# Four graph layers on one core: loads on two queues, closing rows in turns of eight, and scale and shift rows in PSUM

## What was changed

The first loads are divided: edges stay on the queue of SyncE, targets first and with a semaphore for each group; weights and rows go to the queue of ScalarE. The keys and targets of the sort are loaded here too. In the dense ends and three slot stages, scale and shift rows are copied to PSUM once and read from there. The closing stage of the last layer is written anew, in 25 turns of eight slots.

```diff
 @block.sync
-    sp.wait_ge(s_set, 6)
-    for buf, name in ((dsti, "dst"), (srcidx, "src"), (typi, "edge_type_8")): ...
...
+    sp.wait_ge(s_set, 3)
+    edge_list(s_dst, dsti, "dst")
+    ld(s_dst, previ[1:P, :], ...)
+    ld(s_dst, nexti[0:P - 1, :], ...)
+    sp.wait_ge(s_set, 4)
+    edge_list(s_typ, typi, "edge_type_8")
+    sp.wait_ge(s_set, 8)
+    for buf, name in ((weight, "edge_weight"), (srcidx, "src"), (keyi, "src"), (desti, "dst")):
+        edge_list(s_edge, buf, name)
 @block.scalar
+    def ld(dst, src, **kw):
+        act.dma_start(dst, src, **kw).then_inc(s_ld, 16)
...
 @block.vector
-    dve.wait_ge(s_ld, PREP_LOADS)
+    dve.wait_ge(s_dst, 64)
     ch.link(v.tensor_copy(d[:, :], dsti[:, 0:EPP]))
...
+    dve.wait_ge(s_typ, 32)
...
+    dve.wait_ge(s_ld, PREP_LOADS)
...
+    dve.wait_ge(s_edge, 128)
 # sort
-    dve.wait_ge(s_ld, 64)
 # r2_, r3_ to r5_, fin_: rows in PSUM
+    v.tensor_copy(gammarow, rows["L1_gnn_gamma1"][:, :]).then_inc(s_set, 1)
+    v.tensor_copy(betarow, rows["L1_gnn_beta1"][:, :]).then_inc(s_set, 1)
-    v.tensor_tensor(zs, zs, spread(rows["L1_gnn_beta1"], TN), ALU.add)
+    v.tensor_tensor(zs, zs, spread(betarow, TN), ALU.add)
```

More of the change, by code:

```diff
@@ L152, in gnn_kernel @@
             "L3_gnn_b2", "L3_gnn_gamma", "L3_gnn_beta", "L0_gnn_b_self")}
-        biases = {k: sb("bias_" + k, [1, TS, D]) for k in ("L1_gnn_b_l0", "L1_gnn_b_l1")}
+        biases = {k: sb("bias_" + k, [1, TS, D]) for k in ("L1_gnn_b_l0", "L1_gnn_b_l1", "L3_gnn_beta")}
+        lastbeta = biases["L3_gnn_beta"]
         same = sb("same", [P, TP])
@@ L248, in _ @@
[L248 to L268, removed]
+                    def ld(done, dst, src, **kw):
+                        sp.dma_start(dst, src, **kw).then_inc(done, 16)
+                    def edge_list(done, buf, name):
+                        ld(done, buf[0:P - 1, 0:EPP], a[name][0:(P - 1) * EPP].rearrange("(p t) -> p t", t=EPP))
+                        ld(done, buf[P - 1:P, 0:LASTN], a[name][(P - 1) * EPP:E].rearrange("(p t) -> p t", p=1))
@@ L293, in _ @@
                     pe.wait_ge(s_iota, 4)
+                    pe.wait_ge(s_bc, 1)
+                    for k in range(2):
+                        m = nc.tensor.matmul(psr[:, k, :], ones[:, :], dg[:, k, :], start=True, stop=True)
+                    m.then_inc(s_ends, 1)
                     pe.wait_ge(s_ld, PREP_LOADS)
@@ L297, in _ @@
                     m.then_inc(s_wt, 1)
+                    pe.wait_ge(s_cnt, 1)
+                    nc.tensor.matmul(psx[:, 0, :], mleft[:, :], fw[:, :, EPP - 1], start=True, stop=True)
+                    nc.tensor.matmul(psx[:, 1, :], mright[:, :], bw[:, :, 0], start=True, stop=True)
+                    nc.tensor.matmul(psx[:, 2, 0:1], mside[:, :], siderow[:, :], start=True, stop=True).then_inc(s_cross, 1)
                     pe.wait_ge(s_am, 1)
@@ L302, in _ @@
                     m.then_inc(s_wt, 1)
[L303 to L310, removed]
                 @block.scalar
                 def _(act):
+                    n = 0
+                    def ld(dst, src, **kw):
+                        nonlocal n
+                        act.dma_start(dst, src, **kw).then_inc(s_ld, 16)
+                        n += 1
+                    ld(wnat[:, 0, :], a["L0_gnn_W_self"])
+                    ld(wnat[:, 1:R + 1, :], a["L0_gnn_W_rel"].rearrange("r o f -> o r f"))
+                    for k, name in enumerate(("W_l0", "W_r0", "W_l1", "W_r1")):
+                        ld(wnat[:, R + 1 + k, :], a["L1_gnn_" + name])
+                    for k in range(2):
+                        ld(gatbias[:, k:k + 1], a[f"L3_gnn_b{k}"].unsqueeze(1), allow_slow_non_contiguous=True)
+                    for k in range(3):
+                        ld(wnat[:, R + 5 + k, :], a[f"L3_gnn_W{k}"])
+                        for l, name in enumerate(("a_src", "a_dst")):
+                            ld(avec[:, 2 * k + l:2 * k + l + 1], a[f"L3_gnn_{name}{k}"].rearrange("h c -> (h c)").unsqueeze(1), allow_slow_non_contiguous=True)
+                    for k, t in rows.items():
+                        ld(t[:, :], a[k].partition_broadcast(P))
+                    for k, t in biases.items():
+                        for j in range(TS):
+                            ld(t[0:1, j, :], a[k].rearrange("(a f) -> a f", a=1))
+                    assert 16 * n == PREP_LOADS
                     act.wait_ge(s_wt, 1)
@@ L411, in _ @@
                     dve.sem_inc(s_cnt, 1)
+                    dve.wait_ge(s_ld, PREP_LOADS)
+                    for k in range(2):
+                        for l in range(2):
+                            ch.mark(v.tensor_scalar(amat[:, k, l * H:(l + 1) * H], heads[:, :], avec[:, 2 * k + l:2 * k + l + 1], None, ALU.mult))
+                    ch.mark(v.tensor_copy(amat[:, 2, 0:1], avec[:, 4:5]))
+                    ch.link(v.tensor_copy(amat[:, 2, H:H + 1], avec[:, 5:6]))
+                    dve.sem_inc(s_am, 1)
                     dve.wait_ge(s_cross, 1)
@@ L659, in _ @@
                 def _(sp):
[L660 to L665, removed]
+                    sp.wait_ge(s_set, 1)
                     with sp.Fori(0, STEPS) as i:
@@ L1746, in _ @@
                         v.memset(acc[:, :, :], 0.0).then_inc(s_set, 1)
-                        dve.wait_ge(s_set, 1)
+                        v.tensor_copy(gammarow, rows["L1_gnn_gamma1"][:, :]).then_inc(s_set, 1)
+                        v.tensor_copy(betarow, rows["L1_gnn_beta1"][:, :]).then_inc(s_set, 1)
+                        dve.wait_ge(s_set, 3)
                         def edges(s):
@@ L2148, in _ @@
                             ch1, ch1b, ch2, ch2b = Chain(dve, s_ch1, TN + 4), Chain(dve, s_ch1b, 1), Chain(dve, s_ch2, TN + 6), Chain(dve, s_ch2b, 1)
+                            for i, k in enumerate(("L3_gnn_gamma", "L3_gnn_beta")):
+                                v.tensor_copy(psR[:, i, :], rows[k][:, :]).then_inc(s_rows, 1)
+                            dve.wait_ge(s_rows, 2)
                             def first_stats(s):
@@ L2272, in gnn_kernel, with turn_rows, tiles_put, ends_here @@
                 closing(rest_, c)
+            if k_ == 2:
+                c = ExitStack()
+                with c:
+                    cpre = pre + "t_"
+                    TL = 2 * TS
+                    TURNS = TP // TL
+                    GS = GSUM[k_]
+                    acc = sb(cpre + "acc", [P, 2 * TL, W], fp32, c)
+                    cap = sb(cpre + "cap", [P, W], fp32, c)
+                    own = [sb(cpre + f"own{i}", [P, TL, TW], fp32, c) for i in range(2)]
+                    x3in = [sb(cpre + f"x3_{i}", [P, TL, D], fp32, c) for i in range(2)]
+                    z = [sb(cpre + f"z{i}", [P, TL, D], fp32, c) for i in range(2)]
+                    res = [sb(cpre + f"res{i}", [P, TL, D], fp32, c) for i in range(2)]
+                    den = sb(cpre + "den", [P, TL], fp32, c)
+                    psU = [[pb(cpre + f"psU{i}_{q}", [P, TS, D], c) for q in range(2)] for i in range(2)]
+                    psCR = pb(cpre + "psCR", [P, W + D], c)
+                    psC, gammarow = psCR[:, 0:W], psCR[:, W:W + D]
+                    loaded = names(cpre, c, "own_loaded0", "own_loaded1")
+                    x3_loaded = names(cpre, c, "x3_loaded0", "x3_loaded1")
+                    kept = names(cpre, c, "sums_kept0", "sums_kept1")
+                    put = names(cpre, c, "rows_put0", "rows_put1")
+                    rest_ = names(cpre, c, "edge_weighted", "sum_ready", "with_own", "divisor", "chain1", "chain1b", "chain2", "chain2b", "var1", "std1", "norm1", "normalized",
+                                  "scaled", "residual_placed", "added", "var2", "std2", "norm2", "result_ready", "carry_ready", "cleared")
+                    (s_wtd, s_sum, s_with, s_den, s_ch1, s_ch1b, s_ch2, s_ch2b, s_var1, s_std1, s_norm1, s_app1, s_scaled, s_x3, s_added,
+                     s_var2, s_std2, s_norm2, s_res, s_carry, s_set) = rest_
+                    leads[0] += 16
+                    def turn_rows(t, n):
+                        base = t.shape[0] - NSLOT if t.shape[0] > NPAD else 0
+                        return t[base:base + NSLOT, :].rearrange("(p t) f -> p t f", p=P)[:, bass.ds(n * TL, TL), :]
+                    def tiles_put(n):
+                        return min(TL, SIDE + 1 - n * TL)
+                    def ends_here(s):
+                        return isinstance(s.n, int) and s.n == TURNS - 1
+                    with nc.Block() as block:
+                        @block.sync
+                        def _(sp):
+                            def load(s):
+                                wait(sp, s_with, free(s, TL))
+                                sp.dma_start(own[s.par][:, :, :], turn_rows(table, s.n)).then_inc(loaded[s.par], 16)
+                            def load_x3(s):
+                                wait(sp, s_x3, free(s, 1))
```

(164 more changed lines are left out.)

148 lines of the change are left out of this document (42 added, 106 removed).

## What the kernel has to compute

```python
msg = h[src] * alpha[:, :, None]            # alpha = p / (z[dst] + 1e-16)
out = jax.ops.segment_sum(msg, dst, num_segments=N)
out = out.mean(axis=1) + b                  # one head in the last layer
mu = h.mean(axis=-1, keepdims=True)
var = jnp.mean((h - mu) ** 2, axis=-1, keepdims=True)
return (h - mu) * jax.lax.rsqrt(var + LN_EPS) * gamma + beta
...
x = _layernorm(x + _L3_gnn_ref(...))        # residual and outer layer norm
```

## Where the time went without the edit

| | |
|---|---|
| time, median of 3 (lowest to highest) | 6950.87 us (6946.53 to 6956.91) |
| time of the profiled execution | 6948.61 us |
| span of the profiled execution | 6946.9 us |
| VectorE (DVE) busy | 5020.6 us, 72% |
| GpSimd (POOL) busy | 4139.4 us, 60% |
| TensorE (PE) busy | 3696.6 us, 53% |
| ScalarE (ACT) busy | 3393.1 us, 49% |
| mean granted TensorE clock | 0.735 of full speed |

### One profiled run, no edit

One profiled execution on the slowest core, in us unless ns is written; L12 is line 12 of the kernel. 1 busy time (PEld: TensorE's weight loads), 2 busy tenths in 40 slices (PEclk: granted clock), 3 DMA queues, 4 the chain that ended last, 5 costly groups with the idle time before them and its releaser, 6 DMA issues. The chain is left out here.

```text
span 6946.9 us, 91781 instructions
## 1 busy us (share of the span) xinstructions
PE 3696.6 (53%) x18382; PEld 2712.5 (39%) x18382; DVE 5020.6 (72%) x15531; ACT 3393.1 (49%) x8205; POOL 4139.4 (60%) x3636
## 2 busy tenths in 40 slices
PE   3877788888567875664353442466975303500000
PEld 1344566666445554443232321455974202400000
DVE  5788689999856655665655665687458787877997
ACT  0022377777757765554544444576332462254333
POOL 3774488888567767776776777000733373466454
PEclk9999999999778986666555555788985555555555
DMA  4200122322244444444566565798964562454332
GB/s 163 90 0 0 38 96 95 97 97 95 84 136 159 159 143 124 122 122 130 160 155 151 169 191 167 275 337 318 319 241 151 180 211 97 140 188 139 97 96 76
DMA packets 445550, 1008.69 MB, mean 145 GB/s; under 512 B 108792, under 2 KB 113911, under 8 KB 445364
## 3 DMA queue, kind: packets, MB, share of 16 engines
q1 hardware_dynamic: 337556, 854.90, 35.3%
q0 software_dynamic: 107808, 151.92, 9.9%
HBM read 519.97 MB, written 493.63 MB: 146 GB/s over the span
## 5 line engine op out<-in xcount | busy, mean ns | idle before, releaser
L525 POOL DMA_INDIRECT xrow<-T,gidx x588 | 616.3, 1048 | 706.5 <-POOLq L548 503.2
L525 POOL DMA_INDIRECT r_X<-E,gidxb x392 | 427.8, 1091 | 151.2 <-issue 108.8
L1428 PE MATMUL r_psO<-bias_L_gnn_b_l,ones 1*128 1x512 f32 x400 | 279.9, 785 | 318.0 <-ACT r_xT L1457 318.0
L986 PE MATMUL psX<-mask,X 128*128 128x512 f32 x784 | 383.6, 613 | 103.0 <-DVE mask L1119 71.3
L1687 PE MATMUL r_psO<-bias_L_gnn_b_l,ones 1*128 1x512 f32 x200 | 203.3, 1116 | 437.7 <-ACT r_z L1725 437.4
L488 ACT ACTIVATE sd<-var,epsc 128x4 f32<-128x4 f32 (+2 forms) x500 | 149.5, 299 | 545.0 <-DVE var L506 446.8
L999 PEld LDWEIGHTS psM<-wrel,eT 128*128 128x128 f32 x3136 | 366.0, 192 | 24.7 <-issue 24.7
L999 PE MATMUL psM<-wrel,eT 128*128 128x128 f32 x3136 | 374.3, 275 | 0.0
L2359 POOL DMA_INDIRECT out_dram<-r_s_res,outidx x200 | 208.6, 1043 | 267.2 <-ACT r_s_res L493 220.7
L1050 ACT COPY eT<-psX 128x1024 f32<-128x1024 f32 x196 | 197.7, 1008 | 286.2 <-PE psM L999 165.9
L1432 PE MATMUL r_psO<-wsage,r_xT 128*128 128x128 f32 x1600 | 335.3, 330 | 0.0
(11 more groups left out here) (413 smaller groups left out, 14331.0 us busy)
## 6 DMA issues: line engine op xcount, KB each, us to landing
T<-r_lin_out SPq DMA_DIRECT2D x100, 544.0 KB
r_s_own<-T SPq DMA_DIRECT2D x150, 272.0 KB, 2.9
AS<-r_acc SPq DMA_DIRECT2D x147, 256.0 KB, 4.3
T<-n_tout SPq DMA_DIRECT2D x50, 544.0 KB, 3.7
r_lin_nodes<-T SPq DMA_DIRECT2D x50, 544.0 KB, 5.9
T<-r_s_tout SPq DMA_DIRECT2D x100, 272.0 KB, 2.1
r_fin_nodes<-T SPq DMA_DIRECT2D x50, 544.0 KB, 3.8
GS<-r_s_acc SPq DMA_DIRECT2D x98, 264.0 KB, 2.1
```

The costliest lines, as they stand in the source:

```text
L525: pool.indirect_dma_start(out=dst, out_offset=None, in_=table, in_offset=bass.IndirectOffsetOnAxis(ap=index, axis=0), bounds_check=last, o ...
L986: m = t.matmul(psX[:, half * 512:(half + 1) * 512], X[:, s.par * TS + k, :], mask[:, k % 2, half * 512:(half + 1) * 512], start=True, stop ...
L1428: t.matmul(ps[:, :, :], ones[0:1, :], biases[f"L1_gnn_b_l{k_}"][0:1, :, :], start=True, stop=False)
```

## Timing with the edit

The kernel now needs 3.6% less time.

The changed kernel takes 6701.41 us (6694.81 to 6708.98, four runs) against 6948.7 us of the kernel before in the same session: a ratio of 0.9643, 95% interval 0.9627 to 0.966.

What follows compares the result with a forecast made beforehand. The prediction took VectorE to fill the closing stage and a load wait to hold it at the start. 30 + 5 + 156 + 2 = 193 us off gave 6758 us, 8 times in 10 within 6708 to 6815 us.

Steps and rivals of the forecast that it cites:

- the count of what VectorE is spared: Closing stage: 193 us of wide operations out, 70 us of fused ones in, 63 us of short ones out; 186 us less.
- The cost put on hand-overs: Closing stage: 30 us given back for ScalarE-VectorE hand-overs and a longer drain, leaving 156 us off.
- the rows in PSUM: Scale and shift from PSUM: VectorE itself wins nothing, GpSimd may be held up less; 2 us off.
- The way to slower: Closing stage: normalizations one after the other, turns 24 us instead of 14, 65 us more, 6981 us; slower by over 0.2%: 0.04.
- The start: First loads: target cast at about 11 us instead of 40.81, 30 us off; latency of the sort's loads, some 5 us.
- the three terms: Whole kernel: start 30 + 5 us, closing stage 156 us, scale and shift rows from PSUM 2 us.

## Review

### Why the gain was larger than predicted

The prediction was 6758 us within 6708 to 6815 us; the kernel takes 6701 us, 247 us less than before. The direction was right, and so was the count of what VectorE is spared. The cost put on hand-overs was wrong, the rows in PSUM were put at next to nothing without a look at the engine they free, and the range, 50 us on this side, did not allow for the two together.

**The main cause: the closing stage of the last layer went from 541.6 to 351.8 us, 189.8 us of the 252 us by which the two profiled executions differ.** With the closing stage of before put back alone the kernel took 6894 us, 193 us more. The prediction had counted 186 us of VectorE work less (five wide operations of a step out, 200 fused products and sums in, 375 short operations out), and then took 30 us back for hand-overs between ScalarE and VectorE and for a longer drain. The count was nearly right: its three terms, put at 193, 70 and 63 us, measured 193, 69 and 61 us, and VectorE's busy time in the stage, in which overlapping instructions count once, fell by 178.2 us. The 30 us are the step that failed: VectorE's idle time there fell as well, from 78.3 to 66.6 us. The drain behind its last instruction did grow, but by 2.9 us; the idle time before that fell by 14.5 us. The 20.6 us that VectorE had waited for ScalarE's roots vanished, and the new idle times (8.0 us before the scans of the edge sums, 6.5 us for a normalization, 3.3 us for TensorE) are smaller.

That the new order does it, by putting other work between the request for a root and its use, is read from the program and was not tried by itself; nor were turns of eight, the sums on TensorE and the weighing on ScalarE tried one by one, so the share of each stays open. That VectorE paces the stage is shown: with 200 more operations on VectorE it had 48.2 us more to do and the stage took 46.1 us longer; with 32.7 us more on ScalarE the stage took 4.4 us longer. The way to slower, in which ScalarE and VectorE work one after the other at 24 us a turn, did not come: 351.8 us over 25 turns are 14 us each, fill and drain included.

**The scale and shift rows in PSUM were put at 2 us and gave about 20.** The prediction saw rightly that VectorE gains nothing from them (1219 ns a scaling in the last slot stage before, 1214 after) and that GpSimd may be held up less, but gave that no size. A scatter that started inside such a scaling took 1.84 us before and 0.98 us after. In the last of the slot stages, `r5_`, GpSimd's two groups with their gaps fill 561.6 of 576.9 us, so what they are spared is the gain: that stage became 10.9 us shorter. In `r3_` GpSimd was spared 19.0 us, but its wait for VectorE's scans grew from 12.8 to 31.3 us, and the two stages `r3_` and `r4_` became only 2.3 us shorter. With the rows back in SBUF the kernel took 6727 us, and the stages that read them grew by 22.9 us. The prediction had looked at no row of GpSimd's in these stages.

**The start was put at 35 us and gave 36.5 at the first cast of the sort.** The cast of the targets came at 14.20 us instead of the 11 us hoped for, 26.6 us earlier than before and not 30: it waits for four loads, and the last of them kept the queue for 7.38 us. The sort's own loads had cost 9.77 us of waiting, not 5. That the sum of the two came near is luck: one fell short by 3 us and the other was 5 us more. The stretch up to the first layer became 40.0 us shorter; the 3.5 us beyond the first cast are no clear gain, as the way from there to the first layer took 657.6 to 661.3 us in five kernels with the same code, and 661.1 us before.

By these stretches the three terms are 34, 17 and 5 us more than forecast, which is what separates 193 us from the 249 us that they sum to. The stretches with unchanged code add 3 us, which is less than they vary. One thing stays open: the time ahead of the closing stage varied by up to 17 us between kernels that are the same up to there, and executions of one kernel lie as far apart, so the 20 us of the PSUM rows are known by the stages, which agree within 2.4 us from kernel to kernel, and by whole times only roughly.

### What to carry to other kernels

When a stage's pacing engine has its work counted from its own rows, let the count stand, and take a cost for hand-overs off it only if the order of operations leaves the engine nothing to do in between; in this kernel's longer turns it seldom did. Price a change that leaves its own engine's time alone by asking which neighbour it frees, and whether that neighbour fills the stage: busy time plus gaps against the stage's length tells the two cases apart. Cut two traces at the same instructions before any experiment; the whole-program difference hides which part paid.

### What the runs showed of the hardware

A wide two-operand operation on VectorE with both operands in SBUF held up a GpSimd DMA instruction that started inside it (1.84 us beside a scaling and 1.79 us beside a residual, against 0.98 us), and the same scaling with one operand from PSUM did not, at the same length of 1.21 us. It works the other way too: in the closing stage before, the 19 residual sums during which GpSimd's weighing of edges started took 1.74 to 1.75 us, and the other 31 took 0.69 us; the 1093 ns in VectorE's rows are the mean of both kinds. The Trainium skill, page "SBUF — State Buffer", section "Who interferes with whom", says that VectorE with two SBUF inputs contends with a GpSimd instruction that reads SBUF, and that with at most one SBUF input outside the two-port modes it does not. Both observations agree with that: the edge rows that GpSimd weighs lie in SBUF here, and so do the row numbers that such a DMA instruction goes by.
